# One mask multiply over four heads in an attention step, in place of two over two heads each

## What was changed

The two multiplies of a step, each over two heads (128x1024 elements) and each behind the semaphore count of its own exponential, become one over four heads (128x2048 elements) behind the count of the second exponential. The semaphore `pm_ready` rises once a step, and TensorE's wait for it is counted anew.

```diff
-            ("st_full", 64), ("p_ready", 64), ("pm_ready", 64), ("p_used", 32), ("u_ready", 4),
+            ("st_full", 64), ("p_ready", 64), ("pm_ready", 32), ("p_used", 32), ("u_ready", 4),
...
-                    for pr in range(2):
-                        dve.wait_ge(*at("p_ready", b, 2 * n + pr + 1))
-                        if pr == 0 and n % (2 * NT) >= 2:
-                            dve.wait_ge(*at("p_used", b, n - 1))
-                        nc.vector.tensor_tensor(
-                            PM[:, n % 2, 2 * pr:2 * pr + 2, :], PT[:, n % 3, 2 * pr:2 * pr + 2, :],
-                            M1[:, t:t + 1, hs(it)].to_broadcast([P, 2, HALF]), ALU.mult).then_inc(sems["pm_ready"], 1)
+                    dve.wait_ge(*at("p_ready", b, 2 * n + 2))
+                    if n % (2 * NT) >= 2:
+                        dve.wait_ge(*at("p_used", b, n - 1))
+                    nc.vector.tensor_tensor(
+                        PM[:, n % 2, :, :], PT[:, n % 3, :, :],
+                        M1[:, t:t + 1, hs(it)].to_broadcast([P, 4, HALF]), ALU.mult).then_inc(sems["pm_ready"], 1)
...
-                pe.wait_ge(*at("pm_ready", b, 2 * n + 2))
+                pe.wait_ge(*at("pm_ready", b, n + 1))
```

## The computation

```python
scores = jnp.einsum('bhid,bhjd->bhij', q, k) / np.sqrt(dh)
attn = jax.nn.softmax(scores, axis=-1)
out = jnp.zeros_like(q)
for r in range(Wv.shape[0]):
    v_r = (src @ Wv[r] + bv[r]).reshape(Bb, Nn, h, dh).transpose(0, 2, 1, 3)
    mask = (adj_matrix == r)[:, None]
    out = out + jnp.einsum('bhij,bhjd->bhid', attn * mask, v_r)
```

## The kernel as it stood

| what | us |
|---|---|
| median of 3 runs | 2312.44 (2307.32 to 2313.13) |
| span of the profiled execution | 2312.2 |
| TensorE (PE) busy | 1978.8 (86%) |
| VectorE (DVE) busy | 1752.0 (76%) |
| ScalarE (ACT) busy | 1110.2 (48%) |
| mask multiply, 512 instructions on VectorE | 602.9 |
| idle of VectorE just before these, waiting for the exponentials | 208.1 |
| TensorE's weight loads and matmuls, idle until a mask multiply was done | 123.7 and 45.7 |

### Its profile

The page is one execution under the profiler, slowest core; times in us unless marked ns, Lnnn a source line. Parts: engine busy times, 40 slices in busy tenths (PEclk is TensorE's granted clock), DMA queues, the critical chain, the costliest instruction groups (busy, mean ns, idle before and its releaser), DMA issues.

```text
span 2312.2 us, 28449 instructions
## 1 busy us (share of the span) xinstructions
PE 1978.8 (86%) x9176; PEld 779.3 (34%) x9176; DVE 1752.0 (76%) x2088; ACT 1110.2 (48%) x1521; POOL 413.7 (18%) x159
## 2 busy tenths in 40 slices
PE   3676888898988988988898888989898998988997
PEld 1333322253224432244232542225322442243233
DVE  6575987888876778867878788777887778778761
ACT  2343446543653445635455345544465454633552
POOL 0002700064001610035100550006400130012000
PEclk8788879997998979989799888999899997988887
DMA  3115302141022300232020420213102210231000
GB/s 117 37 46 98 112 1 37 31 107 47 1 37 66 100 21 1 37 92 84 10 37 5 107 74 1 37 43 96 46 2 37 47 46 10 37 55 46 1 1 9
DMA packets 37756, 105.29 MB, mean 46 GB/s; under 512 B 5904, under 2 KB 6288, under 8 KB 37456
## 3 DMA queue, kind: packets, MB, share of 16 engines
q1 hardware_dynamic: 37584, 103.12, 18.4%
HBM read 73.35 MB, written 4.19 MB: 34 GB/s over the span
## 4 chain that ended last, share of the span: by engine, by line
issue 54%; PE 19%; POOL 11%; DVE 7%; DMA 6%; ACT 2%; POOLq 0%; DVEq 0%; SPq 0%; ACTq 0%
POOL NM L522 7%; PE pv L1301 6%; DMA AN<-in_adjT 6%; PE st L1293 4%; POOL M L515 3%; DVE MX L1005 3%; PE ms L1229 2%; PE st L1264 1%; DVE PM L1030 1%; DVE LP L879 1%; DVE LP L888 1%; PE ms L1165 1%; POOL PT L489 1%; PE ms L1209 1%; PE ms L1116 1%
## 5 line engine op out<-in xcount | busy, mean ns | idle before, releaser
L1030 DVE TENSOR_TENSOR PM<-PT,M 128x1024 f32<-128x1024 f32 x512 | 602.9, 1221 | 209.3 <-ACT PT L746 208.1
L1005 DVE TENSOR_REDUCE MX<-st 128x1 f32<-128x1024 f32 x512 | 609.0, 1219 | 159.8 <-PE st L1264 157.9
L746 ACT ACTIVATE PT<-st 128x1024 f32<-128x1024 f32 x512 | 496.2, 1020 | 292.1 <-PE st L1293 292.1
L1264 PE MATMUL st<-KS,QS 96*128 96x512 bf16 x1024 | 359.7, 455 | 127.7 <-DVE MX L1005 51.6
L489 POOL TENSOR_TENSOR PT<-PT,POW 128x8 f32<-128x8 f32 x32 | 59.0, 1844 | 1683.4 <-DVE PT L803 1683.4
L1293 PE MATMUL st<-QS,KS 99*128 99x512 bf16 x1024 | 298.2, 415 | 27.8 <-issue 20.0
L1301 PE MATMUL pv<-PM,VV 128*32 128x512 f32 x2048 | 276.0, 612 | 45.7 <-DVE PM L1030 45.7
L1229 PE MATMUL ms<-LP,WHS 128*128 128x512 f32 x512 | 251.9, 618 | 60.4 <-DVE WHS L898 59.1
L1301 PE MATMUL pv<-PT,VV 128*32 128x512 f32 x2048 | 278.5, 616 | 0.0
L654 ACT ACTIVATE LP<-LP,LMIN 128x1024 f32<-128x1024 f32 x128 | 147.0, 1149 | 181.9 <-DVE LMIN L888 181.9
L1264 PEld LDWEIGHTS st<-KS,QS 96*128 96x128 bf16 x1024 | 93.2, 108 | 374.0 <-DVE MX L1005 190.3
(11 more groups left out here) (146 smaller groups left out, 1806.9 us busy)
## 6 DMA issues: line engine op xcount, KB each, us to landing
AN<-in_adjT SPq DMA_DIRECT2D x64, 512.0 KB, 3.5
AM<-in_adjT SPq DMA_DIRECT2D x64, 512.0 KB, 3.4
QS<-QP SPq DMA_DIRECT2D x96, 128.0 KB, 5.3
KS<-QP SPq DMA_DIRECT2D x96, 128.0 KB, 5.5
XT<-in_xT SPq DMA_DIRECT2D x8, 512.0 KB, 3.6
out_T<-PM SPq DMA_DIRECT2D x8, 512.0 KB, 2.6
MAT<-in_mats SPq DMA_DIRECT2D x1, 1280.0 KB, 5.5
QS<-CR SPq DMA_DIRECT2D x48, 8.0 KB
```

What stands on the lines that cost most here:

```text
L746: nc.scalar.activation(PT[:, n % 3, 2 * pr:2 * pr + 2, :], st[pr][:, :, :], ACT.Exp).then_inc(sems["p_ready"], 1)
L1005: nc.vector.reduce_max(MX[:, g, t, h:h + 1], st[tick % 2][:, :, :].rearrange("p a n -> p (a n)"), AX.X).then_inc(sems["mx_read"], 1)
L1030: nc.vector.tensor_tensor(PM[:, n % 2, 2 * pr:2 * pr + 2, :], PT[:, n % 3, 2 * pr:2 * pr + 2, :], M1[:, t:t + 1, hs(it)].to_broadcast([P, ...
L1264: ins = nc.tensor.matmul(st[tick % 2][:, half, :], QS[0:KROWS, h, t * P:(t + 1) * P], KS[0:KROWS, h, hs(half)], start=True, stop=True)
```

## Measured

The edit cost 0.98% of the run time.

The changed kernel takes 2333.56 us (median of 4 runs, 2332.86 to 2336.99) where the kernel before takes 2312.18 us (4 runs, 2307.32 to 2313.13). The ratio is 1.0098 with a 95% interval from 1.0078 to 1.0118, so the kernel became about 1% slower. The profiled execution has a span of 2331.1 us, 18.9 us longer than the 2312.2 us of before. Its mean granted clock of TensorE is 0.888 against 0.887, so the clock does not explain these 18.9 us.

A forecast was written before the change was run, and what follows sets the result against it. It took TensorE to set the pace without side work (2.8 us a step) and VectorE to be full with it. Losses of 7, 3 and 4 us summed to +14 us; it predicted 2325 us, range 2311 to 2338 us.

The forecast's parts named there:

- the steps without side work: Attention of the last two graphs, where TensorE sets the pace: 7 us from the two-step loop plus 3 us from groups' last steps.
- those with side work: Attention of the other six graphs, where side work fills VectorE for most of each group: net 4 us over 12 groups.
- the merged instruction takes about 2.30 us: The one multiply over four heads: estimated at 2.30 us, bounded by the pair's 2.36 us.
- the loop without side work: Last two graphs: products start 0.3 us late per two-step loop, 0.15 us a step, 7 us over some 12 steps in 4 groups.
- the steps at a group's start and end: Last two graphs: the forecast named a group's last step, with nothing spare, 0.85 us in each of 4 groups, 3 us.
- a merged fourth multiply of a group with side work: Six graphs: the pair at 1211.94 still waits for ScalarE; merged, it ends some 0.7 us later and pushes busy VectorE back.
- later ones return 0.06 us each: Six graphs: the next six multiplies each give back 0.06 us before TensorE waits for the last of them.
- The net: Six graphs with side work: delay less the returned time, 0.35 us in each of 12 groups, 4 us.
- The other side of the forecast: All 256 steps: VectorE's queue alone sets the pace, 0.06 us each returns 15 us, 2297 us; over 0.3% faster given 0.10.

## Looking back

### Why the prediction was right, and what it missed

The main cause of the 21.4 us: the merged multiply cannot start until the second exponential of the step has ended, some 0.9 us later than the first of the two multiplies could, and it ends 0.8 to 0.9 us later than the pair did wherever VectorE had been waiting for ScalarE. With two multiplies kept and only the first one's wait moved to the second exponential, the kernel took 2339.78 us against 2309.52 us. The instruction itself is cheaper: 2.29 us against the pair's 2.36 us.

- The direction and the range were right: 2325 us in a range from 2311 to 2338 us was forecast, 2333.56 us came out. The cost was put at 14 us (2325 us is 13 us above the kernel before) and was 21.4 us between the medians, 18.9 us between the two profiled executions. By the traces, the steps without side work cost 11.0 us (forecast 10), those with side work 5.4 us (forecast 4), and the stretches between graphs 3.8 us (not forecast); the rest became 1.3 us shorter.
- That the merged instruction takes about 2.30 us held: 2.29 us. The Trainium skill, in "VectorE: DVE Perf Modes", section "The TRN2 errata — SBUF-src ops pay a fixed extra latency per instruction", states 2291 ns as measured for a float32 tensor-tensor addition of 2048 elements; the trace agrees, with a mean of 2290 ns for this multiplication.
- That the loop without side work becomes bound by the chain of scores, exponentials, multiply and products, at 0.15 us a step, held: the trace shows 2207.35 - 2201.39 = 5.96 us for two steps where two steps took 2188.74 - 2183.09 = 5.65 us, so 0.155 us a step. With the steps at a group's start and end, forecast at 10 us together, it came to 11.0 us over the two graphs. Merged in those two graphs alone, the kernel lost 11.6 us.
- That a merged fourth multiply of a group with side work delays the full VectorE by 0.7 us, and that later ones return 0.06 us each, held as a mechanism. With the later wait alone and two multiplies kept, the first half of such a group grew by 0.70 us; with the first four steps of a group as pairs and the rest merged, it was 0.68 us shorter than with all merged. The return is 0.07 us a step (4.94 us against 5.01 us). The net was put at 4 us over twelve groups and was 5.4 us in the trace.
- The term that was missing: the prediction let the last multiplies of a group with side work hide behind TensorE's waits and put nothing on what comes behind them. TensorE did hide them, but the stretch from the last copy of the sums to the next graph's first score matmul grew by 3.8 us over four graphs. The addition that VectorE makes behind the last multiply frees the input tile of a later load, which goes out 0.84 us later against that copy. In the traces of all seven kernels the stretch is 8.58 us on average at the 16 places where this load goes out behind the copy, and 7.81 us at the 12 where it goes out ahead of it. What ties the load to the matmul stays open: the operands that this matmul needs had been loaded 70 us earlier, and the profile names no wait in front of it.
- The times of the runs do not show that term by themselves. With multiplies merged from step 4 of a group on, where the load is late, the kernel took 2315.35 us against 2309.52 us (ratio 1.0013, interval 0.9993 to 1.0033); with the last three steps as pairs again, 2304.78 us against 2311.68 us on another chip. But between these two kernels the four stretches differ by only 1.3 us in the traces, and at the same mean granted clock of TensorE, 0.893 to 0.895, both took 2302.6 to 2306.5 us.
- The other side of the forecast was a gain of 15 us if VectorE's queue alone sets the pace. With multiplies merged only in nine steps of each group with side work, 108 of them wait 0.0 us for their inputs, and the kernel was measured faster, by 0.23% in the ratio of the runs (interval 0.11% to 0.35%) and 6.9 us between the medians. VectorE saves 108 x 0.07 = 7.6 us there, but that this is the 6.9 us is not shown: the runs had a clock of 0.890 to 0.900 where the kernel before had 0.885 to 0.892, and at 0.890 to 0.892 they took 2311.21 to 2312.19 us, where the kernel before took 2307.07 to 2313.44 us at 0.891 and 0.892. What the trace shows apart from the clock is 0.14 us in the second half of each of 12 groups, 1.6 us. Why the clock was higher stays open.
- The Trainium skill, in "VectorE: DVE Perf Modes", section "Rules for kernel authors", says of chained operations: "Don't try to fuse for perf — DRAIN happens regardless. Minimize op *count*, not sems". By the second sentence alone the change would have been a gain; the runs show a loss wherever the fewer instructions have to wait for more of their input.
- What else stays open: merged in the six graphs with side work alone, the kernel lost 14.6 us, and the trace of its fastest run, which lost 8.9 us, accounts for 6.8 us of that (5.0 in attention, 1.8 in the stretches between graphs). Its mean granted clock was low, 0.880 to 0.885. In the 18 runs of the kernel before, 0.001 of clock goes with about 0.9 us (a line fitted to them), so a clock lower by 0.0056 on average would be some 5 us, an estimate; but one run at 0.884 took 2318.43 us and another 2324.43 us, so the mean clock does not settle it. Whether the later multiplies lower the granted clock was not tried.

### What to carry to other kernels

Before two instructions are merged, look at what ended the wait in front of each of them: if the first was released by an earlier producer than the second, the merge trades an overlap of almost one instruction (0.9 us here) for a little of the engine's own time (0.07 us). Where the engine's queue is full, so that the wait column shows 0.0, the merge costs no wait; whether the kernel gains depends on what sets the pace there. Then follow the instruction behind the merged one on the same engine, since what it releases can be a load for a later graph. And compare the granted clock before a gain of a few microseconds is credited to an edit.

### What the runs showed of the hardware

The spread of a kernel's own runs goes with the mean granted clock of TensorE, most plainly where it is widest: the kernel with multiplies merged from step 4 of a group with side work on took 2302.61 us at 0.895 and 2325.55 us at 0.881. The second half of the score phase, whose instructions no kernel here changed, is one place where it shows. From the windows of the kernel before, graphs 4 and 5 (length, busy time and count of PE, PEld, DVE, ACT and POOL, granted clock, DMA share, GB/s):

```profile
1067.00:1122.00 55.00, 44.04 (x158) 18.50 (x156) 47.68 (x52) 21.66 (x32) 23.46 (x8) 0.84 0.15 49
1341.00:1397.00 56.00, 47.14 (x157) 20.42 (x156) 47.43 (x51) 21.22 (x31) 23.50 (x8) 0.76 0.15 48
```

Nearly the same instructions get 0.84 in one graph and 0.76 in the next, a mixture of the two levels of 1.2 and 2.4 GHz, and the second stretch is 1.4 us longer (56.13 against 54.70 us between the same two instructions). The whole graph with 0.84 took 273.3 us, the one with 0.76 276.3 us. In the changed kernel graphs 3 to 6 all lie between 276.5 and 277.4 us. A difference of a few microseconds between two profiles can therefore come with the clock and not with the edit.
